# Vision tower on one core: half 0 embedded in fp32, statistics by pairs, the mask's buffers filled by ScalarE, and a reordered last pass

### Which function is being tuned?

```python
h = patches @ W.T + b + pos_emb                       # 768 -> 256, fp32
h = h + attn0(layernorm(h))                           # 16 heads of 64, causal within an image
h = h + float_quantize(ffn(layernorm(h)))             # relu, fp8-like hidden values and weights
h = h + attn1(layernorm(h))                           # 16 heads, causal, alibi
# last stage, on x = layernorm(h):
lhs_scale = max(abs(x).max(axis=2), 1e-12) / 127      # rhs_scale per column likewise
q = round(x / lhs_scale); r = round(rhs / rhs_scale)  # int8
h = h + (q @ r) * lhs_scale * rhs_scale
```

### Which lines change?

At the start, pair 1 of the tiles is embedded in fp32 as pair 0 was, so that it is split no more; VectorE takes the statistics of half 0 after each pair, and normalises before it splits the first piece of the weights; the first V product waits for the low part of the weights only ahead of the terms that read it. The two buffers `kept`, which hold the mask under the scores, are filled by ScalarE during the weights' rounding instead of by GpSimd, and the mask is loaded earlier. In pass 3, the last scores stand ahead of the turning of the int8 tokens, the last exponential ahead of the evacuation of the int8 products, and half of the high-part output products of tiles 2 and 3 behind the last attention product. At the end tiles 2 and 3 lie in different banks: tile 3 takes a bank of the slot of the last scores. Tile 2 is completed and announced by itself, and statistics and centring are done tile by tile. The residual of tile 5 is added by GpSimd, that of tile 6 by VectorE.

```diff
             ("tok_bias", tok_bias[:, :], t["tok_bias"]), ("pos", pos[:, :], t["pos"]), *tiles(2), *tiles(3),
+            ("masked", masked[:, :], t["masked"]),
             *weights(0, INIT_ORDER[0]), ("bqkv0", bqkv[0][:, :], t["bqkv0"]),
-            ("keep", keep[:, :], t["keep"]), ("masked", masked[:, :], t["masked"]),
+            ("keep", keep[:, :], t["keep"]),
             ("w1", raw_w1, t["w1"]), ("wo0", raw_wo[0], t["wo0"]), ("w2", w2[:, :, :], t["w2"]),
...
-        def out_of(slot, i):
+        def out_of(p, i):
+            slot = dslot[D_AT[p, "out"] % D_RING]
+            if p == PASSES - 1 and i == HT - 1:
+                return dslot[D_AT[p, "s", UNITS - 1] % D_RING][:, 0, 0:D]
             return slot[:, i // 2, i % 2 * D:(i % 2 + 1) * D]
...
             for i in range(HT, TILES):
-                if i % 2 == 0:
-                    sp.wait_ge(y_ready, HT + (i - HT) // 2 + 1)
+                if i < HT + 2:
+                    sp.wait_ge(y_ready, i + 1)
                 else:
-                    sp.wait_ge(y_last, (i - HT) // 2 + 1)
+                    sp.wait_ge(y_last, i - HT - 1)
                 sp.dma_start(out[:, i, :], y[:, i, :]).then_inc(y_out, 16)
...
-            def finish_sixth():
-                pool.wait_ge(last_scaled, 1)
-                pool.wait_ge(h_kept, 3)
-                pool.tensor_tensor(y[:, HT + 2, :], y[:, HT + 2, :], h[:, HT + 2, :], ALU.add).then_inc(y_ready, 1)
+            def finish_fifth():
+                pool.wait_ge(fifth_scaled, 1)
+                pool.wait_ge(h_kept, 2)
+                pool.tensor_tensor(y[:, HT + 1, :], y[:, HT + 1, :], h[:, HT + 1, :], ALU.add).then_inc(y_ready, 1)
...
             power(1, 1)
-            pool.wait_ge(loaded["masked"], 16)
-            for b in range(2):
-                pool.tensor_copy(kept[:, b, :, :], masked[:, :].rearrange("p (u k) -> p u k", u=1)
-                                 .broadcast_to([P, UNIT, WIN])).then_inc(kept_ready, 1)
             pool.wait_ge(loaded["bo0"], 16)
...
             quantise_first()
-            deviation(8, 2)
+            deviation(9, 2)
             finish_fourth()
-            finish_sixth()
+            finish_fifth()
...
                 c, i = n // HT, n % HT
+                late, ready = None, None
                 if p == 0 and n < HT:
-                    pe.wait_ge(lo_ready, 2)
+                    pe.wait_ge(hi_ready, 2)
                     pe.wait_ge(xt_lo, n + 1)
+                    if n == 0:
+                        late, ready = 2, lambda: pe.wait_ge(lo_ready, 2)
                 elif n == 0:
...
                 split_product(a_use((p, "v", n))[:, :], lambda a, k: xt[:, a, k, i * P:(i + 1) * P],
-                              lambda b, k: wqkv[:, b, k, col:col + HDIM // 2]).then_inc(act_full, 1)
+                              lambda b, k: wqkv[:, b, k, col:col + HDIM // 2], late, ready).then_inc(act_full, 1)
...
+            def open_tile(i):
+                n = D_AT[PASSES - 1, "s", UNITS - 1]
+                pe.wait_ge(slot_emptied[n % D_RING], n // D_RING + 1)
+                for part in (HI, LO):
+                    pe.matmul(out_of(PASSES - 1, i), ident_r[:, :], h_parts[part][1][:, i - 2, :],
+                              start=(part == HI), stop=False)
             def out_hi(p, pairs, tiles=range(HT)):
...
                             outs[p] = d_use((p, "out"))
-                        if i % 2 == 0:
+                        if p == PASSES - 1 and i >= 2:
+                            open_tile(i)
+                        elif i % 2 == 0:
                             open_bank(p, outs[p][0][:, i // 2, :], i)
-                    out = out_of(outs[p][0], i)
+                    out = out_of(p, i)
                     cols = slice(i * P, (i + 1) * P)
...
                     for k in pairs:
-                        mm = pe.matmul(out_of(outs[p][0], i), ot_lo[layer][:, k, i * P:(i + 1) * P],
-                                       wo_hi[layer][k], start=False, stop=(k == PAIRS - 1 and i % 2 == 1))
+                        mm = pe.matmul(out_of(p, i), ot_lo[layer][:, k, i * P:(i + 1) * P], wo_hi[layer][k],
+                                       start=False, stop=(k == PAIRS - 1 and (i % 2 == 1 or p == PASSES - 1 and i == 2)))
                     if pairs[-1] == PAIRS - 1 and i % 2 == 1:
                         mm.then_inc(out_first if i == 1 else outs[p][1], 1)
+                    elif pairs[-1] == PAIRS - 1 and p == PASSES - 1 and i == 2:
+                        mm.then_inc(out_third, 1)
...
-            def embed_first():
-                slot, full = d_use(("embed", 0))
+            def embed_full(s):
+                slot, full = d_use(("embed", s))
                 for k in range(KF):
-                    pe.wait_ge(loaded[f"first{k}"], 16)
+                    if s == 0:
+                        pe.wait_ge(loaded[f"first{k}"], 16)
+                    elif k % 2 == 0:
+                        pe.wait_ge(loaded[f"patches1_{k // 2}"], 16)
                     for i in range(2):
-                        mm = pe.matmul(slot[:, i, 0:D], first[:, k, D + i * P:D + (i + 1) * P],
-                                       tok_w[:, k, :], start=(k == 0), stop=(k == KF - 1))
+                        x = first[:, k, D + i * P:D + (i + 1) * P] if s == 0 else patches[:, 0, k, i * P:(i + 1) * P]
+                        mm = pe.matmul(slot[:, i, 0:D], x, tok_w[:, k, :], start=(k == 0), stop=(k == KF - 1))
                 mm.then_inc(full, 1)
...
                             pe.wait_ge(tok_lo_ready, g + 1)
-                            pe.wait_ge(patch_hi_ready, 3 * (s - 1) + g + 1)
+                            pe.wait_ge(patch_hi_ready, 3 * (s - 2) + g + 1)
                         else:
-                            pe.wait_ge(patch_lo_ready, 3 * (s - 1) + g + 1)
+                            pe.wait_ge(patch_lo_ready, 3 * (s - 2) + g + 1)
                         for e in range(2):
...
                 n = D_AT[PASSES - 1, "s", UNITS - 1]
-                pe.wait_ge(slot_emptied[n % D_RING], n // D_RING + 1)
                 for _ in range(WARM_END):
-                    pe.matmul(dslot[n % D_RING][:, 0, 0:P], ones[:, :], ones[:, :], start=True, stop=True)
+                    pe.matmul(dslot[n % D_RING][:, 1, 0:P], ones[:, :], ones[:, :], start=True, stop=True)
...
                     turn_rhs()
+                    scores(p, 3)
                     turn_quantised()
                 attend(p, 1)
-                scores(p, 3)
+                if p < PASSES - 1:
+                    scores(p, 3)
                 project_v(p, 7)
...
                     out_lo(p, range(4), first)
-                    out_hi(p, range(4), second)
+                    out_hi(p, (0, 1), second)
                     attend(p, 3)
+                    out_hi(p, (2, 3), second)
                     out_hi(p, (4, 5), first)
-                    out_lo(p, range(4), second)
                     out_lo(p, (4, 5), first)
...
                     out_lo(p, (6, 7), first)
-                    for pairs in ((4, 5), (6, 7)):
-                        out_hi(p, pairs, second)
-                        out_lo(p, pairs, second)
+                    out_lo(p, range(4), second)
+                    out_hi(p, (4, 5), second)
+                    out_lo(p, (4, 5), second)
+                    for tile in second:
+                        out_hi(p, (6, 7), (tile,))
+                        out_lo(p, (6, 7), (tile,))
...
             warm_up()
-            embed_first()
-            for s in range(1, HALVES * D_OUT):
+            embed_full(0)
+            embed_full(1)
+            for s in range(2, HALVES * D_OUT):
                 embed(s)
...
             def out_bank(i):
-                return out_of(dslot[D_AT[PASSES - 1, "out"] % D_RING], i)
+                return out_of(PASSES - 1, i)
...
                 else:
+                    exp(p, 3)
                     empty_product(0, 0)
                     empty_product(0, 1)
-                    exp(p, 3)
                     empty_o(p, 2)
...
             def round_patches(s, g):
-                if s == 1:
-                    act.wait_ge(loaded[f"patches1_{g}"], 16)
-                elif g == 0:
+                if g == 0:
                     act.wait_ge(loaded[f"patches{s}"], 16)
...
                 round_tok(g)
-            for s in range(1, HALVES * D_OUT):
+            for s in range(2, HALVES * D_OUT):
                 for g in range(KF // 2):
...
                 split_hi(0, piece)
+            act.wait_ge(loaded["masked"], 16)
+            for b in range(2):
+                act.activation(kept[:, b, :, :], masked[:, :].rearrange("p (u k) -> p u k", u=1)
+                               .broadcast_to([P, UNIT, WIN]), ACT.Copy).then_inc(kept_ready, 1)
             empty_turn("first")
...
             keep_h(0)
-            centre(8, 1, 2, HT)
+            centre(8, 1, 2, 3)
+            centre(9, 1, 3, HT)
             empty_int8(1, 0, 2)
```

(58 more changed lines are left out.)

### Where does the old version spend its time?

The page is one execution under the profiler, slowest core; times in us unless marked ns, Lnnn a source line. Parts: engine busy times, 40 slices in busy tenths (PEclk is TensorE's granted clock), DMA queues, the critical chain, the costliest instruction groups (busy, mean ns, idle before and its releaser), DMA issues.

```text
span 294.0 us, 7992 instructions
## 1 busy us (share of the span) xinstructions
PE 283.9 (97%) x3427; PEld 241.9 (82%) x3430; DVE 223.0 (76%) x440; ACT 170.4 (58%) x304; POOL 101.4 (35%) x114
## 2 busy tenths in 40 slices
PE   8998999999999999999999999999999999999992
PEld 7997878788898788898888878888898978878891
DVE  0589969999758887970478597999962879976766
ACT  3567766755644357737377634666737364678332
POOL 4120270307333203436132310409534110577842
PEclk9999999999999999999999999999999999999999
DMA  7999200000000000310480000000000000000102
GB/s 223 408 403 410 83 2 2 3 2 2 0 4 0 2 1 3 104 43 2 138 329 0 0 2 3 0 2 2 2 2 2 0 2 0 6 0 4 57 18 71
DMA packets 6771, 17.22 MB, mean 59 GB/s; under 512 B 1360, under 2 KB 3024, under 8 KB 6224
## 3 DMA queue, kind: packets, MB, share of 16 engines
q1 hardware_dynamic: 6736, 16.71, 15.5%
HBM read 15.66 MB, written 1.05 MB: 57 GB/s over the span
## 4 chain that ended last, share of the span: by engine, by line
PE 70%; DVE 14%; issue 6%; ACT 3%; POOL 2%; DMA 2%; SPq 2%; DVEq 0%; POOLq 0%
PE banks L598 42%; PE banks L666 5%; PE dslot L713 5%; PE dslot L701 5%; PE dslot L702 4%; PE dslot L644 4%; DVE kept L1509 3%; DVE pt L1545 3%; PE dslot L737 2%; DMA pos<-pos_dram 2%; POOL rstd L401 2%; SPq L363 2%; PE banks L568 1%; DVE patch_lo L1418 1%; DVE rowmax L1521 1%
## 5 line engine op out<-in xcount | busy, mean ns | idle before, releaser
L598 PE MATMUL banks<-xt,wqkv 128*128 128x512 f32 x384 | 91.7, 394 | 0.4 <-ACT ot_hi L1005 0.4
L598 PEld LDWEIGHTS banks<-xt,wqkv 128*128 128x128 f32 x384 | 71.7, 188 | 16.7 <-ACT ot_hi L1005 0.8
L598 PE MATMUL banks<-wqkv,xt 128*128 128x512 f32 x192 | 50.7, 403 | 0.7 <-DVE wqkv L1386 0.7
L1545 DVE STREAM_TRANSPOSE pt<-work 32x512 f32<-32x512 f32 x64 | 45.0, 703 | 1.2
L598 PEld LDWEIGHTS banks<-wqkv,xt 128*128 128x128 f32 x192 | 35.0, 188 | 8.9 <-DVE wqkv L1386 0.9
L483 POOL TENSOR_TENSOR ot_lo<-early,ot_hi 128x512 fp32r<-128x512 f32 x16 | 20.9, 1323 | 59.9 <-ACT ot_hi L1005 59.9
L483 POOL TENSOR_TENSOR ot_lo<-ot_full,ot_hi 128x512 fp32r<-128x512 f32 x14 | 18.4, 1338 | 45.1 <-ACT ot_hi L1005 45.1
L1513 DVE TENSOR_TENSOR work<-dslot,alibi 32x512 f32<-32x512 f32 x32 | 22.0, 687 | 14.0 <-PE dslot L644 13.1
L702 PE MATMUL dslot<-wo_lo,ot_hi 128*128 128x256 f32 x128 | 30.5, 279 | 0.0
L1509 DVE COPY_PREDICATED kept<-keep,dslot 32x512 f32<-32x512 uint32 x32 | 23.7, 739 | 8.4 <-PE dslot L644 5.5
L401 POOL TENSOR_TENSOR rstd<-veps,mhalf 128x4 f32<-128x4 f32 x7 | 10.9, 1560 | 49.1 <-DVE veps L1282 49.1
(11 more groups left out here) (172 smaller groups left out, 534.2 us busy)
## 6 DMA issues: line engine op xcount, KB each, us to landing
work<-wqkv_dram SPq DMA_DIRECT2D x6, 512.0 KB, 11.2
early<-wqkv_dram SPq DMA_DIRECT2D x6, 512.0 KB, 5.6
ot<-w_dram SPq DMA_DIRECT2D x2, 1024.0 KB, 16.1
early<-first_dram SPq DMA_DIRECT2D x6, 256.0 KB, 4.4
early<-patches_dram SPq DMA_DIRECT2D x2, 768.0 KB, 7.2
wo<-wo_dram SPq DMA_DIRECT2D x1, 1024.0 KB, 16.0
early<-wo_dram SPq DMA_DIRECT2D x1, 1024.0 KB, 10.1
early<-patches_dram SPq DMA_DIRECT2D x3, 256.0 KB, 5.3
```

The source lines that it names most:

```text
L598: mm = pe.matmul(out, lhsT(a, k), rhs(b, k), start=((k, a, b) == terms[0]), stop=((k, a, b) == terms[-1]))
L1545: last = dve.transpose(pt[rows, q % 2, :, near], S[rows, q % 2, :, :])
```

### What were the times without the change?

| | before |
|---|---|
| measured, median of 3 | 296.05 us (295.38 to 296.12) |
| the profiled execution | 295.9 us, span 294.0 us |
| granted TensorE clock, mean | 0.999 |
| PE / PEld busy | 283.9 us (97%) / 241.9 us (82%) |
| DVE / ACT / POOL busy | 223.0 us (76%) / 170.4 us (58%) / 101.4 us (35%) |
| chain that ended last | PE 70%, DVE 14%, issue 6%, ACT 3%, POOL 2%, DMA 2% |

### What was expected?

The prediction took TensorE to bound almost everything, with matmuls 283.9 of the 294.0 us span. Its terms, 0.3 + 0.5 + 0 + 0.4 = 1.2 us, taken from 296.05 gave 294.9 us, range 293.6 to 296.0.

### Did it help?

About level: a run takes 0.43% less time than it did.

The changed kernel takes 294.72 us (median of 12 runs, 293.89 to 295.34) against 296.0 us before (12 runs, 295.38 to 296.31): ratio 0.9957, 95% interval 0.9948 to 0.9965, so 1.3 us faster. The forecast was 294.9 us.

What follows compares the result with a forecast made beforehand.

Steps and rivals of the forecast that it cites:

- the start: Before the first V product: fp32 second pair costs 0.9 us more against gaps of 1.37 us; 0.3 us gain taken.
- the mask: First softmax: filling the mask on ScalarE takes 0.95 us off VectorE's chain, giving TensorE 0.5 us at its later gaps.
- the end: Last pass and tail: reordered scores net 0, last scaling starting sooner gains 0.4 us.
- VectorE's order: At the start: first weight split behind the normalisation, not in the wait for the power; VectorE allows 0 to 0.5 us.
- The scores: Last pass: scores ahead of the int8 turn remove a 0.48 us wait but delay attention products about 0.5 us: net 0.
- The tail: After the last product: residual addition, 0.94 us, leaves VectorE ahead of the last scaling, which starts 0.4 us sooner.

### Why was the prediction right, and where its terms were off?

The forecast was 294.9 us in a range of 293.6 to 296.0, from three terms: the start 0.3 us, the mask 0.5 us, the end 0.4 us. The kernel took 294.72 us against 296.0.

**Main cause.** The largest part is the mask. With its two buffers filled by ScalarE instead of GpSimd (and its transfer issued earlier for that), and nothing else changed, the kernel took 295.27 us against 296.08 (the kernel before, measured beside it; ratio 0.9974, 0.9964 to 0.9984), 0.8 us where the whole change gave 1.3. Before, VectorE's first masked copy waited 2.08 us for GpSimd, which computed a power until 38.0 us and then filled the buffers; VectorE was the chain from there to 64 us and, through ScalarE, made TensorE wait at 57 and 67 us. Filled ahead of time, the copy waits for the scores alone and starts 0.64 us earlier, one gap closes and TensorE is 0.62 us ahead at 67 us; from there to 260 us nothing changes. The prediction named this wait and both gaps. It took 0.95 us off VectorE's chain, where 0.64 us came off, and sized TensorE's gain at 0.5 us by the labelled idle time. By the medians the term measured 0.8 us, by the interval 0.5 to 1.1 us, so 0.5 us is at the low end and not refuted.

**The start.** The prediction gave the fp32 product of the second pair 5.4 us, scaled from fp32 warm-up matmuls with 128 columns, and hence 0.9 us more than the split form. That price holds. At the full clock the records of a 128x256 fp32 product start every 0.216 us (40 of them take 8.90 us in one row), so 24 take 5.2 us; a split pair without a wait takes 4.3 us (14.63 to 18.95 us in the kernel before). The Trainium skill's page "FP8 and Floating Point Precision", in "TensorE Precision Notes", says that a true fp32 product takes four passes through the array; an estimate by that rule alone is a third more than the three split products. No run here shows the passes singly; the measured 5.2 us are a fifth more than 4.3 us.

What the prediction left out of this term is when TensorE's clock rises. The granted clock reached the full level (2.4 GHz) at 6.60 us in the trace of the kernel before and at 3.92 us in that of the changed kernel, and up to there the fp32 records start every 0.43 us (1.2 GHz) instead of 0.22. Before, this did not matter: VectorE, held up by the positions' transfer, set the first V product at 25.84 to 26.21 us in four traces, whether the clock rose at 4.24 or at 6.60 us, and TensorE waited 1.4 to 1.6 us for it. With the fp32 pair TensorE itself is the chain. With the rise as late as before (6.55 us) and the fp32 pair alone, the V product started at 25.56 us, 0.3 us earlier, which is the prediction's number, in one trace. With the rise at 3.9 to 4.7 us, and VectorE's new order, it started 0.5 to 1.3 us earlier in three traces. In the times less arrived: adding the start to the mask moved the median from 295.27 to 295.04 us, adding it to mask and end moved it from 295.33 to 294.72. So the start is worth 0.2 to 0.6 us; its exact size stays open, as the runs with this start scatter by more than 1 us.

**VectorE's order.** The prediction feared that the first weight split, taken out of the wait for GpSimd's power, would cost VectorE 0 to 0.5 us. The power itself became shorter, 1.02 us instead of 1.86, since VectorE no longer runs a two-input subtraction beside it. The Trainium skill's page "SBUF — State Buffer", in "SBUF: two separate sides", says that a VectorE instruction with two SBUF inputs and a GpSimd instruction that reads SBUF share one pair of ports, and that the one that starts first holds it for its whole length. The trace agrees where VectorE starts first: the subtraction ran to 20.06 us and the power ended 0.88 us later. Where the power started first, by 0.27 us in one trace, it took 1.02 us, and VectorE's subtraction still took its usual 2.29 us; there the trace shows no wait of VectorE.

**The scores.** The prediction said that scores ahead of the int8 turn remove the 0.48 us wait for the transposed weights but delay the third attention product by 0.5 us, net 0. The mechanism was right, the delay was mis-sized: it is 0.9 to 1.0 us (the lead over the kernel before falls from 2.06 to 1.05 us; with only the end changed the lag grows from 0.18 to 1.10), as TensorE waits for ScalarE twice, 0.51 us for the banks of the int8 transposes and 0.55 us for those of the attention outputs. Net it costs 0.4 us up to the warm-up.

**The tail.** The prediction gave 0.4 us for the last scaling, freed of the residual addition ahead of it. Rows before:

```profile
288.99 0.60 PE L764 MATMUL banks<-rq,early 128*128 128x256 bf16 x4 [0.61 <-DVE early L1354]
...
290.13 0.86 DVE L1361 SCALAR_TENSOR_TENSOR early<-banks,tscale,rsb 128x256 f32<-128x256 f32 x2
...
291.03 0.66 DVE L1367 TENSOR_TENSOR early<-early,h 128x256 f32<-128x256 f32 x1
```

After the change the last product starts at 287.19 us, the scaling at 287.90 us and the additions at 288.69 us. The scaling did start 0.43 us sooner after its product (0.71 instead of 1.14 us), but two additions follow it on VectorE now instead of one (0.92 us instead of 0.66), so VectorE ends 2.42 us after the product instead of 2.70. From the warm-up to the end of the span the new tail gave 0.3 us. With the whole end changed and nothing else, the kernel took 296.26 us against 296.08 (ratio 1.0007, 0.9998 to 1.0015). The term that was mis-sized is the end, 0 + 0.4 us; in the traces it is -0.4 us for the scores and 0.3 us for the tail.

So the total was right in part by luck: the end was forecast about 0.6 us too large, the mask came out at or above its 0.5 us, and the start at its 0.3 us or above.

### What carries over to other kernels?

A buffer that is only filled once belongs on whichever engine is idle long before it is needed; a 1.2 us fill behind a 3.0 us power on GpSimd held the chain of VectorE, and with it TensorE, 0.6 to 0.8 us. Where two chains run nearly level, shortening one leaves the time to the other: here the start went from one transfer (positions) to TensorE itself, with its first chunks and the rise of its clock, and the gain became less steady than the gaps promised. To price an engine's product, divide a long row of a trace by its count, and look first whether the clock was the same. Moving a product forward in TensorE's order is paid by the evacuations behind it, so count which banks the following products wait for.

### What did the runs show of the hardware that was not expected?

TensorE's clock reached its full level at 3.92 to 6.60 us in the eight traces, though TensorE began the same twelve warm-up matmuls at 0.98 us in each, and the fp32 products followed at 3.7 to 3.9 us. A kernel whose first stage waits for something else does not feel it; one whose first stage is TensorE does, by 1.0 us between two traces here (third pair at 14.24 and 15.28 us).

Most kernels with the fp32 pair scatter more. The standard deviation of the runs is 0.90 us with the fp32 pair alone, 0.68 with start and mask and 0.66 with the scores put back, but 0.38 with the whole change, against 0.16 to 0.27 us for the kernel before and the three kernels with the split pair. Three things in the traces can make it. One is the rise of the clock. The second is the first chunks' transfers, now on TensorE's chain (a 0.67 us wait at 6.43 us in one trace). The third is a gap of 0.70 to 0.74 us, attributed to issue, in the middle of the last scores, after the 52nd of 64 matmuls, in two of the four profiled kernels with the fp32 pair. Both have the last scores in their old place, as has the kernel with start and mask, which scatters too. If the earlier scores spare the whole change this gap, that would explain why it scatters less and why the end seems worth 0.3 us behind the new start; no run shows it. In the two traces with the gap the queue of instructions moved a packet at 262 to 264 us; in the kernels whose scores stand in the same place and have no gap it had moved one at 255 to 258 us. The whole change has such a packet at 261 to 262 us and no gap. View of the DMA queues, from 263 to 264 us, of the kernel with the fp32 pair alone:

```profile
q8 instruction: 1, 0.02, 5.7%
```

The Trainium skill's page "Runtime: NRT & Kernel Launch", in "Instruction fetch mechanics", says that each engine's sequencer fetches its code itself, in blocks of 16 KiB through its own queue, while it executes; the packet of 0.02 MB agrees with that. Whose code the packet carried the view does not say; that a late block stops TensorE there is argued from two traces, not shown by an experiment.
